# Value sums read two exponentials earlier in the second attention, and the first batch's query rows sent from a second queue

**Trace summary.** How to read it: one execution, slowest core, us unless ns; L and a number is a source line. 1 busy time by engine, 2 the same in 40 slices (tenths; PEclk the granted TensorE clock), 3 DMA queues, 4 the chain that set the end, 5 groups by cost and what they waited for, 6 DMA issues and landing times. The chain is left out here.

```text
span 1576.0 us, 24659 instructions
## 1 busy us (share of the span) xinstructions
PE 1314.0 (83%) x8443; PEld 735.4 (47%) x8443; DVE 922.8 (59%) x2838; ACT 788.1 (50%) x1543; POOL 519.3 (33%) x476
## 2 busy tenths in 40 slices
PE   3688898899894977853888888998889877999997
PEld 1344444444443646731333333333333235888885
DVE  3557676666654593454767767676777533343543
ACT  1145554455453844422256656556565544555553
POOL 3333552355122563734002303113030003444543
PEclk9976767576555998985568858677687658999998
DMA  4212211220203103432302022020220000000000
GB/s 99 33 29 42 42 20 24 42 42 17 27 2 97 40 0 108 89 67 38 103 16 42 11 32 35 8 42 11 32 38 5 2 7 14 14 13 14 13 20 14
DMA packets 55932, 53.00 MB, mean 34 GB/s; under 512 B 8000, under 2 KB 38720, under 8 KB 55824
## 3 DMA queue, kind: packets, MB, share of 16 engines
q1 hardware_dynamic: 51808, 48.33, 15.7%
q0 software_dynamic: 3696, 2.76, 1.3%
q10 hardware_dynamic: 320, 0.52, 0.1%
HBM read 15.74 MB, written 8.06 MB: 15 GB/s over the span
## 5 line engine op out<-in xcount | busy, mean ns | idle before, releaser
L433 ACT ACTIVATE a_prob<-a_ps_s 128x512 f32<-128x512 f32 (+1 forms) x896 | 465.0, 565 | 418.9 <-PE a_ps_s L505 416.2
L589 DVE TENSOR_REDUCE a_mx<-a_ps_m 128x1 f32<-128x512 f32 x512 | 327.2, 683 | 151.1 <-PE a_ps_m L520 150.2
L542 PE MATMUL a_ps_o<-a_prob,a_vst 128*32 128x256 f32 (+2 forms) x3840 | 365.5, 480 | 45.9 <-ACT a_oT L441 35.3
L520 PE MATMUL a_ps_m<-a_kst,a_qst 24*128 24x512 f32 (+3 forms) x1024 | 348.1, 570 | 46.9 <-DMA a_qst<-a_lo_q 36.9
L505 PE MATMUL a_ps_s<-a_qst,a_kst 25*128 25x512 f32 (+3 forms) x1024 | 309.3, 567 | 31.4 <-DMA a_qst<-a_mrow 22.8
L586 DVE CUSTOM_DVE_ANT_0 a_junk<-a_ps_m,maskw 128x384 f32<-128x384 f32 (+3 forms) x512 | 225.8, 487 | 152.8 <-PE a_ps_m L520 151.8
L505 PEld LDWEIGHTS a_ps_s<-a_qst,a_kst 25*128 25x128 f32 x1024 | 141.6, 238 | 226.9 <-issue 108.8
L520 PEld LDWEIGHTS a_ps_m<-a_kst,a_qst 24*128 24x128 f32 x1024 | 159.4, 239 | 81.7 <-issue 42.1
L542 PEld LDWEIGHTS a_ps_o<-a_prob,a_vst 128*32 128x32 f32 x3840 | 99.4, 130 | 181.6 <-issue 90.8
L371 POOL TENSOR_SCALAR_AFFINE_SELECT a_prob<-a_prob 128x512 f32<-128x512 f32 x128 | 79.5, 634 | 270.4 <-ACT a_prob L433 270.4
L338 POOL TENSOR_TENSOR a_rot_k<-a_rot_k,sin_table 128x512 f32<-128x512 f32 x16 | 20.3, 1270 | 330.6 <-DVE a_rot_k L597 330.6
(11 more groups left out here) (290 smaller groups left out, 1898.6 us busy)
## 6 DMA issues: line engine op xcount, KB each, us to landing
a_kst<-a_hi_k SPq DMA_DIRECT2D x128, 64.0 KB
a_qst<-a_hi_q SPq DMA_DIRECT2D x128, 64.0 KB
f_w<-in_L_ffn_W_dram SPq DMA_DIRECT2D x21, 256.0 KB, 3.5
a_kst<-a_lo_k SPq DMA_DIRECT2D x64, 64.0 KB
a_qst<-a_lo_q SPq DMA_DIRECT2D x64, 64.0 KB
x_tiles<-in_L_attn_x_dram SPq DMA_DIRECT2D x8, 256.0 KB, 4.7
normed_rows_dram<-f_nrm SPq DMA_DIRECT2D x8, 256.0 KB, 2.3
f_hT_hi<-expert_sums_dram SPq DMA_DIRECT2D x4, 512.0 KB, 6.0
```

The source lines that it names most:

```text
L433: act.activation(prob[k][:, i, 0:w], ps_s[g % SB][:, 0:w], ACT.Exp, scale=float(D) ** -0.5)\
L520: last = pe.matmul(ps_m[g % MB][:, col:col + w], qst[r][lo_row:end, t, P * j:P * j + P], kst[r][lo_row:end, t, 0:w], start=True, stop=True)
L542: last = pe.matmul(ps_o[VW * i:VW * i + VW, end - w:end], vst[b % 2][:, j, HG * t + i, :], prob[k][:, i, col + at:col + at + w], start=(j ...
L589: ins = dve.reduce_max(out, bank[:, col:col + w], AX.X)
```

**Starting point.**

| what | value |
|---|---|
| median of 3 runs | 1594.95 us (1583.93 to 1604.51) |
| the profiled execution, its own time | 1577.69 us |
| its span in the profile | 1576.0 us |
| TensorE busy (matmuls) | 1314.0 us, 83% |
| VectorE busy | 922.8 us, 59% |
| ScalarE busy | 788.1 us, 50% |
| mean granted TensorE clock | 0.773 of full speed |

**Computes.**

```python
q, k, v = heads(x @ Wq.T), heads(x @ Wk.T), heads(x @ Wv.T)      # 16 heads of 8 channels
q = q * cos + _rotate_half_interleaved(q) * sin
k = k * cos + _rotate_half_interleaved(k) * sin
attn = softmax(jnp.einsum('bhnd,bhmd->bhnm', q, k) * scale)       # 512 x 512 for each head
out = jnp.einsum('bhnm,bhmd->bhnd', attn, v)
x = _layernorm(x + out)
```

**Patch.** In the second attention `out_read(n - 1)` follows the exponential of step 5 and no longer that of step 7. In both attentions the first batch's query rows are issued by ScalarE, ahead of its first copy of row maxima, and SyncE issues the first batch's key rows alone; for later batches SyncE issues both as before.

```diff
         else:
...
-            self.out_at = 7
+            self.out_at = 5
...
+        def stack_one(eng, b, name):
+            r = b % 2
+            dst, s_dst, hi_rows, lo_rows = ((kst[r], s_kst[r], (D, 2 * D), (0,)) if name == "k" else
+                                            (qst[r], s_qst[r], (0, D), (2 * D,)))
+            for src, s_src, rows in ((hi[name], s_hi[name], hi_rows), (lo[name], s_lo[name], lo_rows)):
+                eng.wait_ge(s_src, b + 1)
+                for i in range(HG):
+                    for row in rows:
+                        eng.dma_start(dst[QUAD * i + row:QUAD * i + row + D, :, :].bitcast(F32),
+                                      src[QUAD * i:QUAD * i + QUAD, :].bitcast(F32)).then_inc(s_dst, 16)
...
             def _(sp):
-                def stack(b):
+                def stack(b, names="kq"):
                     if b >= 2:
                         sp.wait_ge(s_score, (b - 1) * NG * U)
...
+                    for name in names:
+                        stack_one(sp, b, name)
...
                 sp.wait_ge(s_ones, 2)
-                stack(0)
+                stack(0, "k")
                 max_row(0)
...
                 for name, n in START:
+                    if name == "maxT":
+                        act.wait_ge(s_ones, 2)
+                        stack_one(act, 0, "q")
                     read_out(name, n)
```

More of the change, by code:

```diff
@@ L294, in _ @@
             def _(sp):
-                def stack(b):
-                    r = b % 2
+                def stack(b, names="kq"):
                     if b >= 2:
                         sp.wait_ge(s_score, (b - 1) * NG * U)
[L300 to L311, removed]
+                    for name in names:
+                        stack_one(sp, b, name)
                 def max_row(n):
```

**Estimate beforehand.** The prediction took TensorE to set the second attention's pace, with VectorE nearly the limit at full clock. About 22 us from the copy plus 4 from the second queue gave 26, from 1594.95 to about 1569; it predicted 1570, between 1550 and 1594.

**Outcome.** The kernel now needs 3.6% less time.

| | before | after |
|---|---|---|
| median | 1599.73 us, 4 runs (1583.93 to 1609.54) | 1539.63 us, 4 runs (1527.07 to 1544.77) |
| the profiled execution | 1577.69 us, span 1576.0 us | 1544.77 us, span 1543.1 us |
| ratio after / before | | 0.9644 (95% interval 0.9532 to 0.9757) |

The kernel became 3.6% faster, some 57 us, where 26 us were forecast. The range began at 1550 us. Every ratio leaves out the executions that took over 1.5% longer than the quickest of the same kernel; the medians count all. The profiled execution of before was quicker than the four in the table and that of after the slowest of its four, so the two traces differ by 33 us and not by 57; what follows reads where these 33 us lie.

The account below looks back on a forecast made before the run.

Parts of the forecast that it names:

- That TensorE sets the pace and its wait for the copy is on the path: Second attention: VectorE and ScalarE wait for TensorE; nearly all of its 31.8 us wait for the value-sum copy goes.
- That ScalarE has room for the copy between steps 5 and 6: Second attention: ScalarE, idle 161.1 of 400 us, should finish the copy during step 6, before step 7 needs the bank.
- That a denser TensorE may be granted less clock: Second attention: less clock than about 0.7 and a returning VectorE wait leave 20 to 25 us of gain from 31.8.
- That some of the wait would come back as a wait for VectorE: Second attention, full-clock stretches: VectorE, busy 254.9 of 400 us, is nearly the limit, so part of the wait returns.
- That the second queue brings 4 us: First batch's query rows: two queues may drain the transfer backlog faster, 2 us per attention, at most 8 us each.
- The strongest way to a slower kernel, 3% less clock over the stage: Second attention's 470 us of groups: less clock, and early copies delaying ScalarE, give 1605 us; over 2% slower had chance 0.05.

**Why the prediction was wrong in size, and what the change really did.**

The main cause: TensorE paused for about 1.5 us in step 7 of every group of the second attention, waiting for ScalarE to copy the value sums, and these pauses cost granted clock on top of their length. With only the copy moved to step 5 the kernel took 1528.84 us (0.9583 of before), and TensorE's clock in that stage was 0.81 instead of 0.72. With the copy moved and a pause of 1.1 us left in step 7 of every group it took 1591.94 us (1.0025), at 0.69. Between those two TensorE's unbusy time differs by 6.6 us and the stage by 54.8 us.

- *That TensorE sets the pace and its wait for the copy is on the path.* Right. The wait of 35.3 us over the whole stage (31.8 us in the part read ahead) went but for 0.6 us, and so did the 10.6 us of waits for the exponential of step 7, which belong to the same pauses and which I had left out: 45.9 us in all.
- *That ScalarE has room for the copy between steps 5 and 6.* Right. Its busy time did not change (306.9 and 304.8 us), and no new wait for an exponential of any size came.
- *That a denser TensorE may be granted less clock, which with a returning wait for VectorE turns 31.8 us of waits into 20 to 25 us of time.* This is the step that failed, in sign. The clock of the stage rose from 0.72 to 0.77 with the change, and the same 3311 matmuls were busy 26.4 us less. The Trainium skill (TensorE: Matmul & The Clock Gate, Part 1: The HAM clock gate) says that the throttled state is the default and activity releases it. The change agrees with that in direction; the 16 us behind a pause in which TensorE was busy for 15.92 us at 0.50 show that being busy was not enough there.
- *That some of the wait would come back as a wait for VectorE.* Wrong. It came back as a wait for a transfer that I had not looked at: each group's row of maxima, issued by SyncE behind the next batch's 24 transfers of stacked rows. It was 1.5 us before and 36.1 us in 6 waits after, because the group between had become shorter: the one looked at took 11.8 us after the change and 16.7 us before. So of 45.9 us of waits removed, 10.1 us are left as less unbusy time of TensorE; the other 26.4 of the 36.6 us by which the stage became shorter are matmuls at a higher clock.
- *That the second queue brings 4 us.* Nothing measurable: alone it gave 0.9986 (0.9918 to 1.0054). ScalarE began to issue at 33.99 us, while its last copy (begun at 33.93) still ran and not behind it as forecast, but that helped little. In the trace the issue of the query rows ended 1.06 us sooner and 0.36 us of that arrived. TensorE still started 9.1 us after the last issue ended (51.62 - 42.55), so the transfers lagged behind their issue with two queues as with one.
- *The strongest way to a slower kernel, 3% less clock over the stage.* It had the clock moving the wrong way: with only the copy moved the clock rose, and no run of an earlier copy without other changes was slower than before.

The forecast was 26 us and the measured ratio corresponds to 57 us. The waits' net length alone, 10 us in the pair of traces, would have given less than forecast; the clock made up for it and more.

What stays open: why the six long pauses seem to have cost no clock beyond their own length. In the trace after the change each was followed by a stretch at 0.50, of some 8 to over 30 us. Yet when they were gone (rows of maxima on ScalarE's queue, stacked rows begun earlier and query rows by quarters), TensorE's busy time was 425.32 us against 424.74 us with only the copy moved. The clock then fell at places where TensorE hardly paused, as here near the end of the stage:

```profile
1110.00:1170.00 60.00, 58.71 (x388) 19.18 (x384) 40.68 (x90) 36.11 (x71) 0.00 (x0) 0.53 0.01 2
```

Two executions of that kernel had the stage at 469.70 us (0.77) and 446.62 us (0.83), and this spread of 23 us is large beside what is asked for. So that the short pauses cost clock is shown by taking them away and putting them back; what decides the clock besides is not.

**What to carry to other kernels.**

Price a short pause of TensorE that recurs in every group by its length and by the clock it costs: here, with only the copy moved, 31 pauses of 45.9 us went, TensorE's idle time fell by 17.6 us net, and the stage became 55.3 us shorter (520.69 to 465.39). Then follow each transfer that has slack only because the stage is slow: when the stage shortens, the small transfer queued behind large ones ends last, and here a separate queue for it, an earlier start and finer semaphores for the large ones brought 0.9583 down to 0.9262. A higher granted clock is no gain by itself: unused work that raised it to 0.90 made the kernel slower.

**What the runs showed of the hardware that I had not expected.**

- TensorE can be busy without a gap and still be at 1.2 GHz: 15.92 of 16 us busy at a clock of 0.50, in work that is mostly of 24 and 25 rows and of 32 columns. With 48 full 128x128 transposes added among such work the last 79 us of the stage ran at 0.92 where they had run at 0.72, in one trace of each.
- Many short pauses went with less clock than few long ones: 32 waits of 1.1 us with 0.69, six of 4.3 us with 0.81.
- A second issuing queue did not speed up a backlog of 64 KB transfers: from the first issue to the first matmul that needs them, 24 took 25.60 us from one queue and 25.24 us from two.
